# Norm, gates, keys, first heads and the expert or table network of a layer in one block, with the decoding split differently and lanes in another order

### What does this kernel compute?

```python
xn = _layernorm(x)
# attention: mixed = x @ W_qkv; conv of 4 taps; silu; q, k, v; z = x @ W_z
beta = sigmoid(b); g = -exp(A_log) * softplus(a + dt_bias)
def step(S, inp):                       # over 512 tokens, per head
    S = S * exp(gt)
    u = (vt - einsum('bhk,bhkv->bhv', kt, S)) * bt
    S = S + einsum('bhk,bhv->bhkv', kt, u)
    return S, einsum('bhk,bhkv->bhv', qt, S)
...
# layer 0: probs = softmax(mean(x) @ gate_W.T); top 2 of 6
#          out = sum_e p_e * (gelu(x @ W1[e] + b1[e]) @ W2[e] + b2[e])
# layer 1: w = lut[idx]; out = (silu(x @ gate.T) * (x @ up.T)) @ down.T
```

### What was edited?

The blocks for norm and gates, experts or table network, and keys are now one block per layer, `prologue`; its small tiles lie in tiles that only the heads use later. The decay gates are computed before the first key, and the rows of decays are made and stored after the third. TensorE does keys, then experts or the table network, then the first heads. The six experts are summed in PSUM (GpSimd multiplies their second weights by the chosen probabilities beforehand), and two instructions add the sum to x. The table is decoded in 9 slices of up to 480 columns, with 6 of the 8 pairs and the top bit on GpSimd, and VectorE merges after the last key; the first head's convolutions wait for the last merge, as the decoding lies in tiles of theirs. The lanes of the small systems are ordered so that one DMA takes all four quads of a group. ScalarE's queue issues the stores of the keys. The attention block changes only in the places of its blocks in HBM.

```diff
-SLICES = 4
-SLICE = TABLE // SLICES
+SLICE = 480
+SLICES = -(-TABLE // SLICE)
 PAIRS = LUT // 2
-POOL_PAIRS = 3
+POOL_PAIRS = 6
+PREPARED_AFTER = (8, 13)
+BLOCKS_OUT = (0, 2)
...
+    def top_bit(self, pool, s):
+        n = self.width(s)
+        pool.wait_ge(self.idx_in[s % 2], 16 * (s // 2 + 1))
+        if s >= 1:
+            pool.wait_ge(self.bit_ok, s)
+        if s >= 2:
+            pool.wait_ge(self.pairs_ok, (PAIRS - POOL_PAIRS) * (s - 1))
+            pool.wait_ge(self.pool_pairs_ok, POOL_PAIRS * (s - 1))
+        self.nc.gpsimd.tensor_scalar(self.bit[s % 2][:, 0:n], self.idx[:, s % 2, 0:n], LUT // 2 - 0.5, None,
+                                     ALU.is_ge).then_inc(self.bit_ok, 1)
     def make_pair(self, ops, i, s):
-        return ops.tensor_scalar(self.pairs[:, s % 2, i, :], self.bit[:, s % 2, :], self.step[:, i:i + 1],
-                                 self.lut[:, 2 * i:2 * i + 1], ALU.mult, ALU.add)
...
+    def pool_pairs(self, pool, s):
+        if s == 0:
+            pool.wait_ge(self.step_ok, 1)
+        pool.wait_ge(self.bit_ok, s + 1)
+        if s >= 2:
+            pool.wait_ge(self.stored[s % 2], 16 * (s // 2))
+        for i in range(PAIRS - POOL_PAIRS, PAIRS):
+            self.make_pair(self.nc.gpsimd, i, s).then_inc(self.pool_pairs_ok, 1)
+    def merge(self, dve, s):
+        n = self.width(s)
+        dve.wait_ge(self.idx_in[s % 2], 16 * (s // 2 + 1))
+        if s >= 1:
+            dve.wait_ge(self.merged, (PAIRS - 1) * s)
+        for level in range(1, 4):
+            self.nc.vector.tensor_scalar(self.bits[:, level - 1, 0:n], self.idx[:, s % 2, 0:n], 1 << (level - 1), None,
+                                         ALU.bitwise_and).then_inc(self.bits_ok, 1)
+        dve.wait_ge(self.bit_ok, s + 1)
+        if s >= 2:
+            dve.wait_ge(self.stored[s % 2], 16 * (s // 2))
+        for i in range(PAIRS - POOL_PAIRS):
+            self.make_pair(self.nc.vector, i, s).then_inc(self.pairs_ok, 1)
+        dve.wait_ge(self.bits_ok, 3 * (s + 1))
+        dve.wait_ge(self.pairs_ok, (PAIRS - POOL_PAIRS) * (s + 1))
+        merges = ((0, 1, 1), (2, 3, 1), (4, 5, 1), (6, 7, 1), (0, 2, 2), (4, 6, 2), (0, 4, 3))
+        for k, (to, of, level) in enumerate(merges):
+            if max(to, of) >= PAIRS - POOL_PAIRS:
+                dve.wait_ge(self.pool_pairs_ok, POOL_PAIRS * s + min(POOL_PAIRS, max(to, of) - (PAIRS - POOL_PAIRS) + 1))
+            if level > 1:
+                dve.wait_ge(self.merged, (PAIRS - 1) * s + (2 * k - 6 if level == 2 else PAIRS - 2))
+            self.nc.vector.copy_predicated(self.pairs(s, to)[:, 0:n], self.bits[:, level - 1, 0:n],
+                                           self.pairs(s, of)[:, 0:n]).then_inc(self.merged, 1)
...
-def key_blocks(nc, m, L, d, tiles):
+def prologue(nc, m, L, d, tiles):
...
+                def store_rows():
+                    sp.wait_ge(row_steps, 4)
+                    sp.dma_start(m.lane_dram[L][0], rows[:, 0, :]).then_inc(rows_out, 16)
+                    sp.wait_ge(beta_cp, 1)
+                    sp.dma_start(m.lane_dram[L][1], beta_rows).then_inc(rows_out, 16)
+                    for g in range(GROUPS):
+                        for G in range(HGROUPS):
+                            of = slice((g * HGROUPS + G) * LANE, (g * HGROUPS + G + 1) * LANE)
+                            sp.dma_start(m.rows_dram[L][G, :, :, g, :, :].rearrange("kind c b n -> b (kind c) n"),
+                                         rows[of, :, :].rearrange("b kind (c n) -> b (kind c) n", c=CHUNKS)).then_inc(rows_out, 16)
+                def load_lane_rows():
+                    sp.wait_ge(rows_out, 16 * (2 + GROUPS * HGROUPS))
+                    sp.wait_ge(cleared, 1)
+                    for g in range(GROUPS):
+                        lanes = slice(g * P // GROUPS, (g + 1) * P // GROUPS)
+                        for n, dst in enumerate((gain[lanes, :, 1:], beta[lanes, :, :])):
+                            src = m.lane_dram[L][n].rearrange("(g G b) (c r i) -> g (b c r) G i", g=GROUPS, b=LANE,
+                                                              c=CHUNKS, i=QUAD)[g]
+                            sp.dma_start(dst, src[:, :, 1 - n:]).then_inc(lanes_in, 16)
+                def store_products(u):
+                    G, b = divmod(u * LOT, LANE)
+                    sp.wait_ge(kk_cp, (u + 1) * LOT)
+                    src = kkS[:, u % RING, :, :].rearrange("p b (c n) -> p (b c) n", c=CHUNKS)
+                    for r in range(QUADS):
+                        quad = slice(r * QUAD, (r + 1) * QUAD)
+                        sp.dma_start(m.own_dram[L][G, b:b + LOT, :, r].rearrange("b c i j -> i (b c) j"),
+                                     src[quad, :, quad]).then_inc(own_out[u % RING], 16)
+                    for i in range(LOT):
+                        sp.dma_start(m.kk_dram[L][G, :, :, b + i, :],
+                                     kkS[:, u % RING, i, :].rearrange("p (c n) -> p c n", c=CHUNKS)).then_inc(kk_out[u % RING], 16)
+                def load_lanes(G):
+                    for i in range(RING):
+                        sp.wait_ge(own_out[i], 16 * QUADS * len(range(i, (G + 1) * LANE // LOT, RING)))
+                    for g in range(GROUPS):
+                        lanes = slice(g * P // GROUPS, (g + 1) * P // GROUPS)
+                        sp.dma_start(lane_k(G)[lanes], m.own_dram[L][G].rearrange(
+                            "b c r i j -> (b c r) i j")).then_inc(lane_in[G], 16)
...
+                if L == 0:
+                    sp.dma_start(gate_w[:, :, :], d["gate_w"]).then_inc(small_in, 16)
+                    sp.dma_start(before[:, :, :], d["before"]).then_inc(small_in, 16)
+                    sp.dma_start(look.lut[:, :], d["lut"].partition_broadcast(P)).then_inc(look.lut_in, 16)
+                    for s in range(2):
+                        look.load(sp, d, s)
+                    for e in range(EXPERTS):
+                        for dst, name in ((w1[:, e, :, :], "w1"), (b1[:, e, :], "b1"), (w2[:, e, :, :], "w2")):
+                            sp.dma_start(dst, d[name][e]).then_inc(w_in[e], 16)
+                else:
+                    sp.dma_start(table[:, :], m.table_dram).then_inc(table_in, 16)
                 sp.dma_start(heads.taps[:, :, :, :], d[f"taps{L}"]).then_inc(head_taps_in, 16)
                 heads.load_weights(sp, 0)
-                sp.wait_ge(cleared, 1)
-                for r in range(QUADS):
-                    for g in range(GROUPS):
-                        lanes = slice((r * GROUPS + g) * LANE * CHUNKS, (r * GROUPS + g + 1) * LANE * CHUNKS)
-                        for n, dst in enumerate((gain[lanes, :, 1:], beta[lanes, :, :])):
-                            src = m.lane_dram[L][n].rearrange("(g G b) (c r i) -> g r (b c) G i", g=GROUPS, b=LANE,
-                                                              c=CHUNKS, i=QUAD)[g, r]
-                            sp.dma_start(dst, src[:, :, 1 - n:]).then_inc(lanes_in, 16)
+                store_rows()
                 load_key_weights(2)
                 load_key_weights(3)
                 for u in range(LOTS):
-                    store_keys(u)
+                    store_products(u)
...
+                def sum_and_turn_gains():
+                    if L == 0:
+                        pe.wait_ge(gate_v, 3)
+                        pe.wait_ge(small_in, 32)
+                        for k in range(KD):
+                            ins = nc.tensor.matmul(logits, mean_b[:, k, :], gate_w[:, k, :], start=(k == 0), stop=(k == KD - 1))
+                        ins.then_inc(logits_mm, 1)
+                    pe.wait_ge(done_v, V_SP + 3)
+                    nc.tensor.matmul(sums, upto, gm.rearrange("p t h -> p (t h)"), start=True,
+                                     stop=True).then_inc(sums_mm, 1)
+                    pe.wait_ge(ga_ok, 1)
+                    for t in range(CHUNKS):
+                        ins = nc.tensor.transpose(gains_t[:, t * P:(t + 1) * P], ga[:, t, :], eye)
+                    ins.then_inc(gains_mm, 1)
...
+                def join_expert(e):
+                    pe.wait_ge(gelu_ok, 2 * (e + 1))
+                    pe.wait_ge(w2_ok, e + 1)
+                    if e == 0:
+                        pe.wait_ge(row_steps, 4)
+                        pe.wait_ge(beta_cp, 1)
+                    for t in range(CHUNKS):
+                        for half in range(2):
+                            used = HID + half
+                            ins = nc.tensor.matmul(po[:, t // 2, (t % 2) * DIM:(t % 2 + 1) * DIM],
+                                                   hs[0:used, e % 2, half, t * P:(t + 1) * P], w2[0:used, e, half, :],
+                                                   start=(e == 0 and half == 0 and t % 2 == 0),
+                                                   stop=(e == EXPERTS - 1 and half == 1), skip_group_check=True)
+                    ins.then_inc(o_mm, 1)
+                def experts():
```

(195 more changed lines are left out.)

901 lines of the change are left out of this document (335 added, 566 removed).

### What did one profiled run look like?

How to read it: one execution, slowest core, us unless ns; L and a number is a source line. 1 busy time by engine, 2 the same in 40 slices (tenths; PEclk the granted TensorE clock), 3 DMA queues, 4 the chain that set the end, 5 groups by cost and what they waited for, 6 DMA issues and landing times. The chain is left out here.

```text
span 1328.7 us, 22027 instructions; the slowest of 8 cores (1296.3 to 1328.7 us)
## 1 busy us (share of the span) xinstructions
PE 977.1 (74%) x7236; PEld 819.4 (62%) x7236; DVE 988.8 (74%) x1912; ACT 703.7 (53%) x2126; POOL 466.4 (35%) x628
## 2 busy tenths in 40 slices
PE   2482467558998999899988466554689788788786
PEld 2141355447877877787877345443578677667675
DVE  5599687758987888798765627766789788888674
ACT  2110454447666767675763225443676775766652
POOL 0112046045616653661211000541841761671021
PEclk9995788769998999898887678877789989999988
DMA  1220477464355355434520205674555455445430
GB/s 35 75 95 17 128 194 213 124 173 127 108 158 143 110 183 167 124 112 131 160 83 24 72 8 153 167 191 124 153 157 159 128 151 156 133 129 142 140 104 8
DMA packets 198222, 164.80 MB, mean 124 GB/s; under 512 B 102984, under 2 KB 167880, under 8 KB 196958
## 3 DMA queue, kind: packets, MB, share of 16 engines
q1 hardware_dynamic: 198110, 163.40, 42.6%
HBM read 119.45 MB, written 43.88 MB: 123 GB/s over the span
## 5 line engine op out<-in xcount | busy, mean ns | idle before, releaser
L1648 POOL TENSOR_TENSOR fac_l<-den_l,powers 128x4 f32<-128x4 f32 x48 | 47.7, 1007 | 249.9 <-DVE den_l L1584 249.8
L845 POOL TENSOR_TENSOR late_t_l<-late_t_l,late_step_l 128x30 f32<-128x30 f32 (+9 forms) x180 | 113.1, 628 | 14.1
L843 POOL TENSOR_TENSOR late_step_l<-late_k,late_t_l 128x30 f32<-128x30 f32 (+9 forms) x180 | 108.6, 603 | 13.0
L455 DVE SCALAR_TENSOR_TENSOR v_all_l<-pj_l,taps_l,v_all_l 128x511 f32<-128x511 f32 x144 | 106.9, 742 | 6.9 <-ACT v_all_l L438 3.5
L429 PE MATMUL pj_l<-x_high,w_high_l 128*128 128x512 f32 (+2 forms) x240 | 101.4, 422 | 7.7 <-DVE q_all_l L455 4.6
L1640 POOL TENSOR_TENSOR qd_l<-q_all_l,row_runs_l 128x512 f32<-128x512 f32 x40 | 53.5, 1359 | 146.9 <-PE kk_l L1138 135.4
L1286 PE MATMUL gb_l<-wo_l,gT_l 128*128 128x256 f32 x384 | 93.0, 394 | 2.6 <-ACT Z_l L1440 2.6
L843 POOL TENSOR_TENSOR pool_step_l<-lane_k_l,lane_t_l 128x30 f32<-128x30 f32 (+14 forms) x60 | 35.3, 588 | 167.4 <-DVE lane_t_l L790 162.8
L429 PE MATMUL pj_l<-x_high,w_low_l 128*128 128x512 f32 (+2 forms) x240 | 89.9, 374 | 0.8 <-DVE W_l L1538 0.7
L429 PE MATMUL pj_l<-x_low,w_high_l 128*128 128x512 f32 (+2 forms) x240 | 90.0, 375 | 0.0
L1594 DVE SCALAR_TENSOR_TENSOR x<-gb_l,fac_l,x 128x256 f32<-128x256 f32 x192 | 77.7, 476 | 14.8 <-POOL fac_l L1648 14.1
(11 more groups left out here) (222 smaller groups left out, 2819.4 us busy)
## 6 DMA issues: line engine op xcount, KB each, us to landing
w_raw_l<-in_wx SPq DMA_DIRECT2D x32, 640.0 KB, 4.8
row_gains_l<-rows_dram SPq DMA_DIRECT2D x32, 512.0 KB
row_runs_l<-rows_dram SPq DMA_DIRECT2D x32, 512.0 KB
zT_l<-z_dram SPq DMA_DIRECT2D x24, 512.0 KB, 5.0
k_dram<-keys_l SPq DMA_DIRECT2D x32, 256.0 KB, 3.2
kk_dram<-key_kkS_l SPq DMA_DIRECT2D x32, 256.0 KB, 3.0
z_dram<-z_out_l SPq DMA_DIRECT2D x32, 256.0 KB, 2.8
kT_l<-k_dram SPq DMA_DIRECT2D x32, 256.0 KB, 3.0
```

Of the source, the lines that this page charges most:

```text
L455: self.nc.vector.scalar_tensor_tensor(out, src, self.taps[:, a, t, i:i + 1], out, ALU.mult, ALU.add).then_inc(self.tap if i else self.conv ...
L843: ops.tensor_tensor(prod, bcast(K[:, j, j + 1:], 2, j), bcast(t[:, j, 0:j], 1, below), ALU.mult).then_inc(solve, 1)
L845: ops.tensor_tensor(t[:, j + 1:, 0:j], t[:, j + 1:, 0:j], prod, ALU.subtract).then_inc(solve, 1)
```

### How long did it take before?

| | value |
|---|---|
| median time | 1322.41 us |
| profiled execution, its own time | 1330.49 us |
| span of its slowest core (core 1) | 1328.7 us |
| spans of the 8 cores | 1296.3 to 1328.7 us |
| TensorE matmul busy | 977.1 us (74%) |
| VectorE busy | 988.8 us (74%) |
| ScalarE busy | 703.7 us (53%) |
| GpSimd busy | 466.4 us (35%) |
| mean granted clock | 0.876 |
| window 80 to 120 us: TensorE, VectorE busy, clock | 24.47 us, 39.69 us, 0.80 |
| window 120 to 160 us: TensorE, VectorE busy, clock | 10.07 us, 29.86 us, 0.60 |
| window 240 to 640 us: TensorE, VectorE busy, clock | 344.09 us, 321.06 us, 0.92 |

### What was expected?

VectorE was taken to bound the prologue, through key stage and decoding. Layer 0 gains 48 us, layer 1 18, attention none: 66 us of 1322 gives 1256, said as 1258 us with some new gate stalls, range 1236 to 1286.

### What happened to the run time?

Change in run time: -3.0%.

The changed kernel took 1286.12 us (median of 4 runs) against 1324.01 us of the kernel before: ratio 0.9696, 95% interval 0.963 to 0.9762. The change is faster by some 40 us, where 66 us were forecast.

A forecast was written before the change was run, and what follows sets the result against it.

The forecast's parts named there:

- a forecast 48: Layer 0 prologue: ends near 221 us instead of 269, 48 us earlier, with first heads starting near 169 us and taking 52.
- a forecast 18: Layer 1 prologue: first key 36 us earlier, half taken back by the table network moved behind the keys, leaving 18 us.
- Keys start at 31 us and end at 98 us: Layer 0 key stage: starts at 31 us, takes 59 us plus about 8 us of gates and rows, ends at 98 us.
- Decoding costs 6.9 us a slice, GpSimd fits beneath: Layer 0 table: VectorE 6.9 us a slice, 62 us for nine, 71 with two preparations; GpSimd's six pairs 4.4 us a slice.
- not 36: Layer 1: first key convolution starts near 772 us instead of 808, 36 us earlier, as the table network's 9.72 us wait goes.
- The network took back 22 us (forecast 18): Layer 1 table network: some 18 us on TensorE, moved behind the keys, takes back half of the 36 us.
- Slower through a chain of GpSimd, VectorE and store (1331 us): Layer 0 decoding serial, 5 + 7 + 3 us a slice: nine take 135 us instead of 62, total 1331 us; slower had chance 0.03.

### Why was the prediction right, and where its terms missed?

The forecast was a gain of 66 us, 1258 us; the kernel took 1286.12 us against 1324.01 (ratio 0.9696, some 40 us), at the very edge of the range (1236 to 1286). The direction and the main mechanism were right, the size of layer 0 was not. That the time came out at the edge and not beyond it is in part luck: layer 0 gave 12.2 us of a forecast 48, and layer 1 26.4 us of a forecast 18; with layer 1 as forecast the kernel would have taken 8 us more.

**The main cause of the gain is idle time that left the two prologues.** Ahead of the keys, VectorE had stood behind the ends of blocks, the gates, the stores of the rows and the expert or table network. In one block the first key convolution came some 125 us earlier in layer 0 (26.6 us instead of 151.3) and 44.6 us earlier in layer 1. The work moved behind the keys, and in layer 0 a new stall, took most of that back: the prologues ended 12.2 and 26.4 us earlier, together the measured gain, while attention changed by 1 us. VectorE was idle for 340 us before and 298 us after on the slowest core, and its busy time moved by 7 us of 989. The other part of the change, fewer DMAs by the order of lanes, was run alone in the kernel before and gave ratio 0.9983 (0.9963 to 1.0004). Of the early start itself one part was taken back: with layer 1's rows of decays again made and stored ahead of its first key, that key came 13.1 us later and the prologue took 6.1 us more. How the rest divides among block ends, overlap of the gates and summing the experts in PSUM wasn't tried part by part.

**"Keys start at 31 us and end at 98 us" failed in its second half.** They started at 26.6 us and ended at 116 us, as the engines nearly stood still for 26 us. I had summed engines and taken the queue of DMA issues for free. Six loads of 89 rows, 178 KB each at some 25 GB/s, held the queue to 56 us; the stores of the gates' rows, ready at 38.8 us, were issued from 58 us and the next key weights at 64 us. With these loads cut into 80 and 9 rows the kernel took 1263.56 us (ratio 0.9549 for 0.9696, some 19 us less), and the prologue of layer 0 22.1 us less. With the key weights alone moved ahead in the queue it took 1286.12 us: the wait only moved to the lane rows, 29.02 us. On a DMA the Trainium skill, "DMA: Bandwidth & Descriptors", section "Why a DMA increments its semaphore by 16 and not by 1", says that it runs on the largest number of engines up to 16 that divides the slowest dimension of both its sides; for 89 rows that is one. The traces agree: about 25 GB/s at 0.07 to 0.08 of the 16 engines for 89 rows, and with the loads cut 226 GB/s at 0.90 from 12 to 24 us, in which all six experts' loads were issued.

**"Decoding costs 6.9 us a slice, GpSimd fits beneath" was mis-sized.** A slice took 9.0 us, and the decoding with its two preparations 89 us in the place of 71. I had scaled both engines' instructions by their width, from a kernel in which VectorE had five pairs and GpSimd three; there GpSimd was done before VectorE's predicated copies of the slice began. With six on GpSimd its pairs run beside the copies, and each lengthens the other's instructions: GpSimd's pair from 742 to 1202 ns. The sum also left out the top bit of each slice on GpSimd, 1.4 us alone and 1.7 us beside VectorE; with it GpSimd was busy as long as the slice took. With GpSimd's instructions in seven of the nine slices cut to 16 columns, which leaves the rest of its share uncomputed, VectorE's copies fell from 0.83 to 0.63 us and a slice to 6.6 us, near the forecast 6.9; the prologue of layer 0 took 16.4 us less, and 1270.94 us were measured. The Trainium skill, "SBUF — State Buffer", section "Who interferes with whom", says that a VectorE instruction with two SBUF inputs contends with a GpSimd instruction that reads SBUF, as the second input comes through a read interface that they share. The pairs of 16 columns that still took 905 to 1099 ns agree with that. That each keeps the other out for its whole length isn't shown: seven copies of 0.63 us, six pairs of 0.74 and the top bit of 1.4 would be 10.2 us one after another, and the slice took 9.0.

The two misses, 22.1 us of queue and 16.4 us of decoding, each measured by itself, cover the 36 us that layer 0 fell short; both mended at once wasn't run.

**Layer 1 was under-estimated, 18 us for a measured 26.4.** The first key came 44.6 us earlier, not 36: it stood behind 21.7 us of norm, gates and key weights, where the forecast left 30. The network took back 22 us (forecast 18), the key stage 6 us more than before (64.7 for 59). The first heads took 47 us instead of 58, with the two preparations now ahead of them, inside the network's 22 us; I had that term at nothing. An early start isn't worth its full length either: held back by 13.1 us, the first key lengthened the prologue by 6.1 us, as the keys then waited less (7.1 us for 10.9) and had the rows' 2.6 us behind them.

**Slower through a chain of GpSimd, VectorE and store (1331 us)** did not come: a slice took 9.0 us and not 15, and both engines were busy 56 of 58 us.

**The clock** isn't seen to play a large part. The mean on the slowest core is 0.882 for 0.876 before. During the stall TensorE had little to do for 26 us (1.73 us of matmuls), the clock of that window was 0.57 of full speed, near the lower of its two levels (1.2 of 2.4 GHz), and the first key projection after it shows 0.77 us a matmul where the last ones before it had 0.39 to 0.48 us; two matmuls later it was down to 0.50 us. In the first 257 us as a whole the clock was 0.79, for 0.85 before; what that cost layer 0 wasn't tried.

### What carries over to other kernels?

When blocks are joined, list the queue of DMA issues as an engine of its own: sum what stands ahead of each load or store that the new order needs early, at the rate that the trace shows for it, and look for an issue that takes microseconds rather than 0.4. A wait names only the transfer that came last, so a load moved forward alone may change nothing. When work is moved to an engine that will now run beside another all the time, don't scale durations from a stretch in which the two seldom met; take them from rows where both are busy with the same kinds of instructions, and count every instruction that moves.

### What did the runs show of the hardware that was not expected?

- A load of 89 rows of 2 KB moved at about 25 GB/s and, from the second on, delayed the issue behind it by some 6 us; split into 80 and 9 rows, two issues took 0.72 us and the issues behind them 0.35 us. Splitting six of them was worth some 13 us in the kernel before and some 19 us in the changed one (9.9 and 22.1 us of layer 0 up to the attention).
- A GpSimd `tensor_scalar` on 128 x 16 took 905 to 1099 ns beside VectorE's predicated copies, and on 128 x 480 1202 ns beside them and 742 ns without them; beside them its time says little of its size.
- Sixteen loads or four for the same lane rows made no measurable difference (ratio 0.9983, interval 0.9963 to 1.0004).
